# Moving the V gathers of the first and last sequences and splitting the last weight product into three fp32r terms

## The chip, the cores and the metric

One core of a Trainium2 chip runs the whole program. The metric is the device time of one execution in microseconds, the median of three runs. The engines are TensorE (PE; its weight loads are shown as PEld), VectorE (DVE), ScalarE (ACT), GpSimd (POOL) and SyncE (SP), which only issues transfers here.

## What is computed

32 sequences of 32 tokens with 512 features pass four layers, each added to x:

```python
x = x + L0(x)   # a 512x512 weight for each sequence, chosen by its adapter
x = x + L1(x)   # attention: 32 query heads, 8 key heads of 128, 512 cached keys in 16 pages + 32 new
x = x + L2(x)   # a 32x32 weight for each sequence, over its tokens
x = x + L3(x)   # base = x @ W.T, plus a gated sum of low-rank experts (top 2 of 8)
# in L1: q, k, v = x@Wq.T, x@Wk.T, x@Wv.T; rmsnorm and rope on q, k;
#        kc, vc = k_cache[block_table], v_cache[block_table]
#        o = softmax(q k^T * scale, masked) @ v ; out = o @ Wo.T
```

Everything is float32.

## The kernel before

Each engine has its own instruction stream; semaphores order them. A large product is computed in three fp32r terms: ScalarE copies an operand into an fp32r tile (`_hi`), VectorE subtracts that from the original (`_lo`), and TensorE adds up hi x hi, hi x lo and lo x hi in PSUM. The stages follow one another.

**QKV.** 1024 tokens are eight tiles of 128 (`NT`), and the weights of Q and K are ten blocks of 512 columns. A unit is one tile times one block: 12 matmuls (L967), then ScalarE squares, VectorE multiplies with the tables of the rotation (L1282, L1289), POOL adds the two halves and computes the inverse root of the mean square (`units`, L624 to L629, for unit u), ScalarE scales, TensorE transposes (`turn`, L979), ScalarE stages and SP stores. Eight units are an iteration, and there are ten (`ITERS`). POOL's stream is a loop over iterations 0 to 3, then iterations 4 and 5 written out, and then a loop over 6 to 9. In the two that are written out each of the 16 units is followed by one gather (`gather`, L614): an indirect DMA that brings 128 rows of 2 KB of the V cache (256 KB) into `vt`. A group is half of a sequence's V (four key heads) and takes four gathers (`NCH`), so these 16 are groups 0 to 3, the V of sequences 0 and 1. SP loads the K pages of sequence 0 in iteration 4 and those of sequence 1 in iteration 9.

After the 80 units for Q and K come 16 units for V, which SP stores in four parts each (L486) from a ring of four buffers (`V_RING`, wait in L865), and SP loads the first Q and K.

**Attention.** 256 pairs of a sequence and a key head, eight tiles of 32 pairs (`TP`). In slot n TensorE computes the scores of pair n (L1030), transposes the probabilities of pair n - 2 (`turn_probs`, L1045) and multiplies pair n - 3 with V (`values`, L1067). After each four pairs the new keys follow (L1053, L1080). In POOL's stream `new_columns(t, x)` belongs to four pairs: it prepares the new columns (L674), stores a sequence's output and loads its new V (L678, L680), and issues the four gathers of the group three ahead. In the last tile the 16 pairs of the last two sequences (n from 16, `FIRST_LATE`) are divided by their sum on POOL before they are transposed (`normalise`, L702), so TensorE's `turn_probs` waits there for POOL. `late_group(x)` does four such pairs and then calls `new_columns`. Group 62 is fetched by `new_columns(7, 3)`, ahead of pair 16's division, and group 63 by one gather behind the division of pairs 17, 19, 21 and 23. From pair 28 POOL also divides the first output head (L694), once its load has landed.

**Output heads.** 32 heads, three terms each (L1121). ScalarE and VectorE split head and weight (L918, L920, L1406, L1410); POOL divides them ahead of that (L694).

**Last layers.** For eight tiles t: the layer 2 product (L1141), transposes (L1145), ScalarE's copy into `r3t` (L929), the hidden product (L1151), and then the base product with `w3_sb` (`base`, L1157), four plain float32 matmuls of 512 columns for each tile, each recorded as two instructions. Tiles 0 to 5 are computed while VectorE works out the gates (L1434 to L1463). Then TensorE transposes the gated hidden values (L1165), VectorE copies them (L1469), and for each tile TensorE adds the expert product (L1171); `base(6)` and `base(7)` stand ahead of those of their tiles. VectorE adds the residual (L1474) and SP stores (L598).

## Time and profile before

| what | value |
| --- | --- |
| median of three runs | 1236.73 us (1236.55 to 1237.1) |
| the profiled execution | 1238.66 us, span 1237.0 us |
| PE busy | 1165.5 us (94%) |
| DVE busy | 844.2 us (68%) |
| ACT busy | 811.9 us (66%) |
| POOL busy | 717.9 us (58%) |
| mean granted clock of TensorE | 0.992 of full speed |

The busy shares are means over stages with different limits. The times in the rows below are microseconds from the start of the span; a bracket behind a row is the idle time ahead of it and what ended that.

### The profile page before, as it was taken

What the parts mean: (1) busy time and instruction counts of PE and PEld (TensorE: products, weight loads), DVE (VectorE), ACT (ScalarE), POOL (GpSimd) and SP (SyncE); (2) the same over time, 40 slices, a digit from 0 to 9 for tenths busy, and PEclk for the clock granted to TensorE, in tenths of its full rate; (3) what the DMA queues carried; (4) which work ended last, traced back from release to release, by engine and by line L of the source; (5) the groups of instructions that cost most, each with busy time, mean ns of one, the idle gap of its engine ahead of it and who ended that gap; (6) DMA issues with size and microseconds to landing.
All of it is one profiled execution on the core that took longest, in us unless ns stands there. A gap on an engine that the chain in (4) does not pass through costs nothing.

```text
span 1237.0 us, 27562 instructions
## 1 busy us (share of the span) xinstructions
PE 1165.5 (94%) x7914; PEld 1001.0 (81%) x7914; DVE 844.2 (68%) x1861; ACT 811.9 (66%) x1823; POOL 717.9 (58%) x707
## 2 busy tenths in 40 slices
PE   2899998799998999999999999999998799999998
PEld 1467686578877999999999999999997777777763
DVE  5667886588823787777777777777876645555452
ACT  2366776688845888888888888888886622222210
POOL 0366779988820566676676666667666735534200
PEclk9899999999999999999999999999998999999999
DMA  8999757645565899989898989989994677776001
GB/s 339 414 409 366 279 157 233 209 154 156 191 175 145 271 310 331 326 292 331 295 325 301 325 292 317 316 286 309 320 312 139 231 249 252 265 240 185 4 1 68
DMA packets 216288, 312.93 MB, mean 253 GB/s; under 512 B 20420, under 2 KB 176836, under 8 KB 207108
## 3 DMA queue, kind: packets, MB, share of 16 engines
q1 hardware_dynamic: 189090, 224.34, 54.4%
q0 software_dynamic: 26240, 86.79, 20.4%
q10 hardware_dynamic: 866, 0.79, 0.2%
q8 instruction: 32, 0.52, 0.2%
q14 instruction: 60, 0.49, 0.1%
HBM read 265.57 MB, written 46.27 MB: 252 GB/s over the span
## 4 chain that ended last, share of the span: by engine, by line
PE 77%; POOL 7%; issue 4%; DVE 4%; DMA 3%; SPq 3%; ACT 2%; POOLq 0%; ACTq 0%; DVEq 0%
PE o_ps L1067 18%; PE s_ps L1030 16%; PE proj_ps L967 12%; PE acc L1121 12%; PE pt_ps L1045 9%; DMA w_sb<-w 2%; PE o_ps L1080 2%; PE acc L1157 2%; POOL straight L624 2%; PE l_ps L955 2%; POOL vt L614 2%; PE turn_ps L979 2%; DVE wo_lo L1410 2%; POOL rstd L629 2%; POOL meansq L626 1%
## 5 line engine op out<-in xcount | busy, mean ns | idle before, releaser
L614 POOL DMA_INDIRECT vt<-vcache,v_now x256 | 293.4, 1146 | 70.9 <-issue 64.1
L1067 PE MATMUL o_ps<-probs_t,vt 128*128 128x128 f32 x2048 | 271.5, 276 | 0.4 <-issue 0.3
L1373 DVE CUSTOM_DVE_ANT_0 probs<-s_ps,mask 128x544 f32<-128x544 f32 x256 | 184.0, 719 | 110.4 <-issue 108.9
L1067 PEld LDWEIGHTS o_ps<-probs_t,vt 128*128 128x128 f32 x2048 | 249.8, 192 | 0.8 <-issue 0.8
L880 ACT ACTIVATE probs_t<-pt_ps 128x512 f32<-128x512 f32 x256 | 152.1, 594 | 79.2 <-PE pt_ps L1045 78.8
L898 ACT ACTIVATE probs<-probs,low 128x544 f32<-128x544 f32 x256 | 190.4, 744 | 0.0
L1328 DVE TENSOR_TENSOR k_lo<-kt,k_hi 128x544 fp32r<-128x544 f32 x256 | 187.2, 732 | 1.7 <-ACT k_hi L837 1.7
L1030 PE MATMUL s_ps<-k_hi,q_hi 128*128 128x288 f32 (+1 forms) x512 | 169.6, 331 | 2.8 <-DVE low L1373 2.8
L837 ACT ACTIVATE k_hi<-kt 128x544 fp32r<-128x544 f32 x256 | 167.3, 655 | 0.0
L624 POOL TENSOR_TENSOR straight<-straight,crossed 128x512 f32<-128x512 f32 x80 | 113.8, 1422 | 89.4 <-DVE sumsq L1294 88.9
L967 PE MATMUL proj_ps<-w_hi,x1t_hi 128*128 128x512 f32 x384 | 158.3, 412 | 5.1 <-ACT square L868 2.5
L1045 PE MATMUL pt_ps<-const,probs 128*128 128x128 f32 x1024 | 154.2, 273 | 4.2 <-POOL probs L702 4.2
L967 PE MATMUL proj_ps<-w_hi,x1t_lo 128*128 128x512 f32 x384 | 150.6, 392 | 0.0
L967 PE MATMUL proj_ps<-w_lo,x1t_hi 128*128 128x512 f32 x384 | 149.9, 390 | 0.0
L1030 PE MATMUL s_ps<-k_hi,q_lo 128*128 128x288 f32 (+1 forms) x512 | 147.4, 288 | 0.0
L1030 PE MATMUL s_ps<-k_lo,q_hi 128*128 128x288 f32 (+1 forms) x512 | 146.8, 287 | 0.0
L694 POOL TENSOR_TENSOR o_raw<-o_raw,inv_b 128x960 f32<-128x960 f32 (+1 forms) x33 | 90.4, 2766 | 83.9 <-DMA o_raw<-o_scratch 75.6
L674 POOL TENSOR_TENSOR new_p<-probs,small 128x128 f32<-128x128 f32 x60 | 35.2, 586 | 165.6 <-ACT probs L898 165.6
L918 ACT ACTIVATE o_hi<-o_raw 128x1024 fp32r<-128x1024 f32 x32 | 33.9, 1061 | 136.4 <-PE acc L1121 136.4
L1045 PEld LDWEIGHTS pt_ps<-const,probs 128*128 128x128 f32 x1024 | 118.2, 141 | 4.8 <-POOL probs L702 4.8
L784 ACT ACTIVATE rotated<-straight,rstd 128x128 f32<-128x128 f32 x320 | 101.9, 392 | 26.0 <-POOL rstd L629 25.7
L1121 PE MATMUL acc<-wo_hi,o_hi 128*128 128x512 f32 x256 | 102.5, 400 | 10.5 <-DVE wo_lo L1410 10.0
(121 smaller groups left out, 2212.9 us busy)
## 6 DMA issues: line engine op xcount, KB each, us to landing
kt<-kcache SPq DMA_DIRECT2D x512, 128.0 KB
w_sb<-w SPq DMA_DIRECT2D x33, 1024.0 KB, 11.7
w_raw<-wqkv SPq DMA_DIRECT2D x22, 1024.0 KB, 5.8
qk_scratch<-staged SPq DMA_DIRECT2D x80, 256.0 KB, 3.4
q_raw<-qk_scratch SPq DMA_DIRECT2D x32, 512.0 KB
o_scratch<-o_sb POOLq DMA_DIRECT2D x30, 512.0 KB
inv_b<-inv_scratch SPq DMA_DIRECT2D x8, 1920.0 KB, 15.4
o_raw<-o_scratch SPq DMA_DIRECT2D x7, 2048.0 KB, 11.4
```

Of the source, the lines that this page charges most:

```text
L614: pool.indirect_dma_start(vt[:, k, j], None, vcache.rearrange("r (f n) -> (r f) n", f=HALVES), bass.IndirectOffsetOnAxis(ap=v_now[:, c, f ...
L624: pool.tensor_tensor(straight[:, r], straight[:, r], crossed[:, c], ALU.add)\
L837: act.activation(k_hi[:, r].rearrange("d (a b) -> d a b", b=PSIZE), kt[c][:, :, hk * PSIZE:(hk + 1) * PSIZE], ACT.Copy).then_inc(s_khi, 1)
L880: act.activation(probs_t[:, n % 2], pt_ps[n % 2][:, :], ACT.Copy).then_inc(s_ptc, 1)
L898: act.activation(mine, mine, ACT.Exp, bias=low[:, n % 4:n % 4 + 1], scale=-1.0, accum_out=into).then_inc(s_exp, 1)
L967: last = pe.matmul(proj_ps[n % 2][:, :], a[:, k, xs], w[:, c, k], start=(k == 0 and w is w_hi and a is x1t_hi), stop=(k == KC - 1 and a is ...
L1030: last = pe.matmul(scores_ps[:, lo:hi], q[:, c, hk * P:(hk + 1) * P], k[:, r, lo:hi], start=(q is q_hi and k is k_hi), stop=(q is q_lo))
L1045: last = pe.transpose(pt_ps[n % 2][:, j * P:(j + 1) * P], probs[:, n % (2 * PER), j * P:(j + 1) * P], ident)
L1067: last = pe.matmul(o_ps[:, h, 0:P], vt[:, f, j, h * D:(h + 1) * D], probs_t[:, n % 2, j * P:(j + 1) * P], start=(j == 0), stop=False)
L1121: last = pe.matmul(acc[t][:, :], a[:, n % 2, t * P:(t + 1) * P], w[:, n % 2], start=(first and a is o_hi and w is wo_hi), stop=(last_head ...
L1328: dve.tensor_tensor(k_lo[:, r].rearrange("d (a b) -> d a b", b=PSIZE), kt[c][:, :, hk * PSIZE:(hk + 1) * PSIZE], k_hi[:, r].bitcast(F32).r ...
L1373: dve.tensor_tensor_reduce(probs[:, n % (2 * PER)], scores_ps, mask[:, n // HK % 2], -SCALE, 3e38, ALU.add, ALU.min, low[:, n % 4:n % 4 + 1])\
```

## The change

Three edits. (1) POOL's loop runs over all ten QKV iterations without gathers, and the 16 gathers of sequences 0 and 1 follow one another behind it. (2) In the last tile group 62 is no longer fetched by `new_columns(7, 3)`. Its four gathers stand behind the divisions of pairs 16, 17, 18 and 20, and those of group 63 behind pairs 22, 23, 24 and 26 (`FETCH_AT`). (3) The base product uses three fp32r terms: ScalarE makes `w3_hi` and `r3t_hi` by copies, VectorE subtracts for `w3_lo` ahead of its residual sums, POOL subtracts for `r3t_lo`, and `base` issues 12 matmuls of 512 columns for a tile where it had four float32 ones. The new tiles lie over `o_raw` and `inv_b1`, so their writers wait for the last use of those.

```diff
--- before.py
+++ after.py
@@ -125,7 +125,7 @@
     x1_dram = nc.dram_tensor("x1_scratch", (NB * SEQ, HID), F32).ap()
 
     ctx = ExitStack()
-    stage_a, stage_b, stage_c = ExitStack(), ExitStack(), ExitStack()
+    stage_a, stage_b, stage_c, stage_d = (ExitStack() for _ in range(4))
     with ctx:
         def sem(name):
             return ctx.enter_context(nc.semaphore(name))
@@ -264,6 +264,16 @@
         inv_b = [sc("inv_b0", [P, NB, P]), inv_b1]
         acc = [stage_c.enter_context(nc.psum_tensor(f"acc{i}", [P, HID], F32)) for i in range(NT)]
         stage_c.close()
+
+        def sd(name, shape, dt=F32):
+            return stage_d.enter_context(nc.sbuf_tensor(name, shape, dt))
+
+        r3t_hi = sd("r3t_hi", [P, NT, KC, P], F32R)
+        r3t_lo = sd("r3t_lo", [P, NT, KC, P], F32R)
+        sd("gap2", [P, (133504 - 32768) // 4])
+        w3_hi = sd("w3_hi", [P, KC, HID], F32R)
+        w3_lo = sd("w3_lo", [P, KC, HID], F32R)
+        stage_d.close()
 
         def gated_ps(t):
 
@@ -347,6 +357,10 @@
         s_res3 = sem("s_res3")
         s_r3turn = sem("s_r3turn")
         s_r3t = sem("s_r3t")
+        s_w3hi = sem("s_w3hi")
+        s_w3lo = sem("s_w3lo")
+        s_r3hi = sem("s_r3hi")
+        s_r3lo = sem("s_r3lo")
         s_hid = sem("s_hid")
         s_hidc = sem("s_hidc")
         s_gap = sem("s_gap")
@@ -369,6 +383,7 @@
         LAST = PAIRS - TP
         FIRST_LATE = TP - LATE * HK
         TURN_TOTALS = FIRST_LATE + 2
+        FETCH_AT = (0, 1, 2, 4, 6, 7, 8, 10)
 
         def last_sequence(t, n):
 
@@ -628,28 +643,25 @@
                     pool.wait_ge(s_meansq, u + 1)
                     pool.tensor_tensor(rstd[:, r], meansq[:, r], minus_half[:, :], ALU.pow)\
                         .then_inc(s_rstd, 1)
-                    if isinstance(i, int):
-                        b = i - (GROUP_ITERS - 1)
-                        if n == 0:
-                            rows_of(b, b)
-                            pool.wait_ge(s_rows, b + 1)
-                        gather(b, n // NCH, n % NCH)
-
-            with pool.Fori(0, GROUP_ITERS - 1) as i:
+
+            with pool.Fori(0, ITERS) as i:
                 units(i)
             pool.wait_ge(s_index, 1)
             pool.wait_ge(s_x1lo, NT)
             for c in range(2):
                 pool.wait_ge(s_x1out[c], 16 * NT // 2)
-            units(GROUP_ITERS - 1)
-            units(GROUP_ITERS)
-            with pool.Fori(GROUP_ITERS + 1, ITERS) as i:
-                units(i)
+            for b in range(2):
+                rows_of(b, b)
+            pool.wait_ge(s_rows, 2)
+            for b in range(2):
+                for f in range(HALVES):
+                    for j in range(NCH):
+                        gather(b, f, j)
 
             def new_columns(t, x):
                 k, y, z = TP // PER * t + x, x + UNITS_KEPT - 1, x + UNITS_KEPT
                 mine = TP // PER * t + y
-                fetch = not isinstance(mine, int) or UNITS_KEPT <= mine < GROUPS - 1
+                fetch = not isinstance(mine, int) or UNITS_KEPT <= mine < GROUPS - 2
                 rows = z % HALVES == 0 and (not isinstance(mine, int) or mine + 1 < GROUPS)
                 if rows:
                     for f in range(HALVES):
@@ -707,12 +719,13 @@
                 for n in range(x * PER, x * PER + PER):
                     normalise(n)
                     early = n - FIRST_LATE
-                    if early < HK:
-                        if early == 1:
+                    if early in FETCH_AT:
+                        f, j = FETCH_AT.index(early) // NCH, FETCH_AT.index(early) % NCH
+                        if early == FETCH_AT[0]:
                             pool.wait_ge(s_rows, NB)
-                            pool.wait_ge(s_pv, PER * (GROUPS - UNITS_KEPT))
-                        if early % 2 == 1:
-                            gather(1, 1, early // 2)
+                        if j == 0:
+                            pool.wait_ge(s_pv, PER * (GROUPS - UNITS_KEPT - 1 + f))
+                        gather(1, f, j)
                     elif early in (HK + PER, HK + PER + 2):
                         pool.wait_ge(s_oin[0], 64)
                         half = slice(0, NORMED // 2) if early == HK + PER else slice(NORMED // 2, NORMED)
@@ -740,6 +753,12 @@
             with pool.Fori(1, HK // 2) as i:
                 for n in range(HEADS):
                     head(i, n)
+
+            pool.wait_ge(s_olo, HQ)
+            for t in range(NT):
+                pool.wait_ge(s_r3hi, t + 1)
+                pool.tensor_tensor(r3t_lo[:, t], r3t[:, t], r3t_hi[:, t].bitcast(F32), ALU.subtract)\
+                    .then_inc(s_r3lo, 1)
 
 
         @block.scalar
@@ -924,12 +943,23 @@
             with act.Fori(1, HK // 2) as i:
                 for n in range(HEADS):
                     head(i, n)
+            act.wait_ge(s_late, 16 * 4)
+            act.wait_ge(s_onorm, HQ + 1)
+            for k in range(KC):
+                act.activation(w3_hi[:, k], w3_sb[:, k], ACT.Copy).then_inc(s_w3hi, 1)
             for t in range(NT):
                 act.wait_ge(s_r3turn, t + 1)
                 act.activation(r3t[:, t], acc[t][:, :].rearrange("p (c n) -> p c n", c=KC), ACT.Copy)\
                    .then_inc(s_r3t, 1)
+            act.wait_ge(s_olo, HQ)
+            for t in range(2):
+                act.wait_ge(s_r3t, t + 1)
+                act.activation(r3t_hi[:, t], r3t[:, t], ACT.Copy).then_inc(s_r3hi, 1)
             act.wait_ge(s_gap, 1)
             act.activation(gate[:, 1], gate[:, 0], ACT.Exp).then_inc(s_gexp, 1)
+            for t in range(2, NT):
+                act.wait_ge(s_r3t, t + 1)
+                act.activation(r3t_hi[:, t], r3t[:, t], ACT.Copy).then_inc(s_r3hi, 1)
 
 
         @block.tensor
@@ -1153,8 +1183,12 @@
                 last.then_inc(s_hid, 1)
 
             def base(t):
+                pe.wait_ge(s_w3lo, KC)
+                pe.wait_ge(s_r3lo, t + 1)
                 for k in range(KC):
-                    pe.matmul(acc[t][:, :], r3t[:, t, k], w3_sb[:, k], start=(k == 0), stop=False)
+                    for a, w in ((r3t_hi, w3_hi), (r3t_hi, w3_lo), (r3t_lo, w3_hi)):
+                        pe.matmul(acc[t][:, :], a[:, t, k], w[:, k],
+                                  start=(k == 0 and a is r3t_hi and w is w3_hi), stop=False)
 
             for t in range(NT - 2):
                 pe.wait_ge(s_hidc, t + 1)
@@ -1420,6 +1454,10 @@
                 for n in range(HEADS):
                     head(i, n)
             dve.wait_ge(s_late, 16 * 4)
+            for k in range(KC):
+                dve.wait_ge(s_w3hi, k + 1)
+                dve.tensor_tensor(w3_lo[:, k], w3_sb[:, k], w3_hi[:, k].bitcast(F32), ALU.subtract)\
+                   .then_inc(s_w3lo, 1)
             for t in range(NT):
                 dve.wait_ge(s_acc, t + 1)
                 dve.tensor_tensor(res2[:, t], acc[t][:, :], res1[:, t], ALU.add).then_inc(s_res2, 1)
```

## Rows read from the trace of the kernel before

**Rows 1.** The page, part 4: the chain that ended last, by engine.

```profile
PE 77%; POOL 7%; issue 4%; DVE 4%; DMA 3%; SPq 3%; ACT 2%; POOLq 0%; ACTq 0%; DVEq 0%
```

**Rows 2.** Busy time by stretch: us, PE, PEld, DVE, ACT, POOL busy, PEclk, DMA share, GB/s.

```profile
180.00:250.00 70.00, 56.66 (x270) 43.18 (x269) 44.42 (x87) 45.02 (x114) 63.42 (x67) 1.00 0.68 214
...
261.00:348.00 87.00, 87.00 (x436) 72.14 (x435) 73.88 (x133) 73.98 (x188) 76.55 (x82) 1.00 0.54 166
...
347.00:367.00 20.00, 18.40 (x85) 14.90 (x84) 3.43 (x8) 8.81 (x19) 1.01 (x1) 1.00 0.66 175
```

**Rows 3.** POOL's groups from 176 to 252 us: the gathers.

```profile
L614 POOL DMA_INDIRECT vt<-vcache,v_now x16 | 17.2, 1078 | 3.3 <-issue 2.7 <-POOL v_now L608 0.6
```

**Rows 4.** TensorE's timeline in the QKV stage: start us, us, what.

```profile
183.63 0.60 PE L979 MATMUL turn_ps<-const,rotated 128*128 128x128 f32 x4
...
255.48 0.60 PE L979 MATMUL turn_ps<-const,rotated 128*128 128x128 f32 x4
...
277.93 0.60 PE L979 MATMUL turn_ps<-const,rotated 128*128 128x128 f32 x4
```

**Rows 5.** The DMA view from 180 to 247 us: the software queue.

```profile
q0 software_dynamic: 1200, 3.93, 17.8%
```

**Rows 6.** ScalarE's timeline while V is projected.

```profile
376.08 0.60 ACT L868 ACTIVATE square<-proj_ps 128x512 f32<-128x512 f32 x1 [5.10 <-DMA v_scratch<-square]
```

**Rows 7.** POOL's timeline where attention begins.

```profile
400.38 0.50 POOL L674 TENSOR_TENSOR new_p<-probs,small 128x128 f32<-128x128 f32 x1 [52.37 <-ACT probs L898]
```

**Rows 8.** Timeline of the last tile, at pairs 16 to 18.

```profile
935.93 0.16 DVE L1358 RECIPROCAL inverse_late<-total_late 128x1 f32<-128x1 f32 x1 [0.96 <-ACT probs L898]
...
939.62 2.04 POOL L702 TENSOR_TENSOR probs<-probs,inverse_late 128x512 f32<-128x512 f32 x2
...
940.72 1.11 PE L1045 MATMUL pt_ps<-const,probs 128*128 128x128 f32 x4 [2.85 <-POOL probs L702]
```

**Rows 9.** TensorE's first score matmuls of pairs 10, 18 and 31 (chain, then timeline).

```profile
918.96 0.75 PE s_ps L1030 x6
...
936.89 0.37 PE L1030 MATMUL s_ps<-k_hi,q_hi 128*128 128x288 f32 x1
...
977.12 0.40 PE L1030 MATMUL s_ps<-k_hi,q_hi 128*128 128x288 f32 x1
```

**Rows 10.** POOL's timeline in the last tile.

```profile
952.56 0.60 POOL L678 DMA_DIRECT2D o_scratch<-o_sb  x1
...
953.15 0.76 POOL L680 DMA_DIRECT2D vn<-v_scratch  x1
...
961.04 1.04 POOL L702 TENSOR_TENSOR probs<-probs,inverse_late 128x512 f32<-128x512 f32 x1 [1.66 <-DVE inverse_late L1358]
...
962.23 1.31 POOL L614 DMA_INDIRECT vt<-vcache,v_now  x1
...
963.57 0.41 POOL L674 TENSOR_TENSOR new_p<-probs,inverse_late 128x128 f32<-128x128 f32 x1
```

**Rows 11.** VectorE's timeline, two splits of an output head.

```profile
984.26 2.77 DVE L1406 TENSOR_TENSOR o_lo<-o_raw,o_hi 128x1024 fp32r<-128x1024 f32 x1 [4.12 <-ACT wo_hi L920]
...
1163.93 1.23 DVE L1406 TENSOR_TENSOR o_lo<-o_raw,o_hi 128x1024 fp32r<-128x1024 f32 x1 [3.72 <-ACT wo_hi L920]
...
1169.48 1.23 DVE L1406 TENSOR_TENSOR o_lo<-o_raw,o_hi 128x1024 fp32r<-128x1024 f32 x1 [3.72 <-ACT wo_hi L920]
```

**Rows 12.** Timeline of the last layers.

```profile
1174.12 5.48 DVE L1425 TENSOR_TENSOR res<-acc,res 128x512 f32<-128x512 f32 x8 [2.81 <-PE acc L1121]
...
1196.48 20.76 PE L1157 MATMUL acc<-w_sb,r3t 128*128 128x512 f32 x48
...
1198.30 0.21 ACT L932 ACTIVATE gate<-gate 128x8 f32<-128x8 f32 x1 [8.06 <-DVE gate L1439]
...
1201.26 1.70 DVE L1463 SCALAR_TENSOR_TENSOR hid<-hid,picks 128x128 f32<-128x128 f32 x8
...
1217.08 1.04 PE L1165 MATMUL acc<-const,hid 128*128 128x128 f32 x8
```

## The prediction

> **What bounds the kernel now.** I read the chain that ended last first [rows 1]: 77% of it is TensorE's and 7% POOL's, so a gain has to come from a stretch where TensorE waits, or from TensorE's own work. Then I took the stretches of the three edits one by one.
>
> In the QKV stage the busy table by stretch shows two states [rows 2]. From 261 to 348 us TensorE is busy for all of 87.00 us. From 180 to 250 us it is busy for 56.66 of 70, and POOL for 63.42. The second is the stretch with the gathers, 16 of them, 1.078 us each and 3.3 us of idle time ahead of them [rows 3]: 20.5 us of POOL's time. The timeline gives the price on TensorE's side [rows 4]. The transpose of a unit begins at 255.48 and, seven units later, at 277.93, so an undisturbed unit takes 3.21 us. Between 183.63 and 255.48 lie 17 units in 71.85 us, and 17 x 3.21 are 54.5. The gathers cost the path 17.3 us, a little under POOL's 20.5, since POOL had some time to spare in each unit.
>
> In the last tile the timeline shows POOL ahead of TensorE [rows 8]: the inverse of pair 16 is there at 936.09 us, POOL begins to divide at 939.62, because the four gathers of group 62 stand in between, and TensorE begins to transpose at 940.72 after 2.85 us of idle time. Those four transposes then last 1.11 us. The score matmuls show the sum of it [rows 9]: pairs 10 to 18 are eight slots in 17.93 us, 2.24 us each; pairs 18 to 31 are 13 slots in 40.23 us, where 13 x 2.25 are 29.2. So 11.0 us are lost there, and about 0.4 us of them belong to the transposes of the sums, which stay.
>
> In the last layers TensorE is the bound [rows 12]: from 1196.48 to 1217.08 us it does nothing but six tiles of `base`, 3.43 us each. Two more tiles stand later, in series with the rest.
>
> **Part 1, the first gathers.** Removed from the path: 17.3 us, with no other limit to expect, since in the undisturbed stretch TensorE is at its own pace, though that stretch includes the page loads of sequence 1, as iteration 4 includes those of sequence 0 [rows 2]. Added: 16 gathers in a row behind unit 79 and two small copies. At 1.078 us and some 0.2 us of issue they take 20 us of POOL, which does nothing else until the first new columns, so its 52.37 us of idle time ahead of 400.38 cover them [rows 7]. Their data is first wanted by the values of pair 0, one slot or so ahead of that, which leaves 52 - 20 - 3 = 29 us from the last issue.
>
> What is not covered for certain is the DMA side. The software queue took 17.8% of 67 us for 16 gathers [rows 5], 11.9 us of all 16 DMA engines, 0.75 us for one. In their new place, 347 to 367 us on the old clock, the engines are busy for a share of 0.66 already [rows 2], which leaves 6.8 us of 20 free. About 5.1 us of transfer are left over and are done later, among the stores of V. Those stores are on the path: ScalarE already waits up to 5.10 us for them [rows 6]. Bounds of the delay: nothing, if the stores slip in between the gathers, and 5.1 us if all of the excess stands ahead of them; with an idle time as long as that, TensorE could also run some matmuls at the lower clock, as the transposes behind the 2.85 us did (1.11 us, where the ones of the QKV stage took 0.60 for the same four) [rows 4, 8], up to 3 us more. I take 2.5 us, half of the excess, because part of the stores' wait of before was for SP's own late issues and gives way. Part 1: -17.3 + 2.5 = -14.8 us.
>
> The Trainium skill (DMA: Bandwidth & Descriptors, section Queues, rings and completion order) states that each DMA engine serves its queues in turn, a whole packet at a time. By that the stores would not stand behind all gathers but behind one packet each time, and the delay would be nearer to the lower bound; no row of mine shows it.
>
> **Part 2, the last gathers.** Removed: four gathers ahead of pair 16's division. Added: one behind each of eight divisions. On POOL a division takes 1.04 us, a gather with its issue 1.46 (962.08 to 963.54), the new columns 0.41, the store and load of a sequence 0.60 and 0.76 [rows 10]. Pairs 16 to 19 now have four divisions, three gathers and the rest: 4.2 + 4.4 + 1.8 = 10.3 us, against 9.0 us of TensorE's pace and 0.4 for the transposes of the sums. Pairs 20 to 23: 4.2 + 4.4 + 0.4 = 9.0 us, just the pace. Pairs 24 to 27 have two gathers and 7.5 us. The first division can start at 936.1 and is done at 937.2, before TensorE's scores of pair 18 are through (936.89 and about 0.8), so the stall of 2.85 us and the slow matmuls behind it are gone. POOL then falls behind by about 0.9 us in the first four pairs, keeps that through the next, and the new columns of pairs 20 to 23 stand behind the gather of pair 23, as they stood behind one before: another us or so. Of the 10.6 us I leave 2.6 as loss: -8 us. Bounds: all 10.6 if POOL's lag fits into the pipeline's slack, and 4 if the lag is felt twice over (6.6 left).
>
> The waits of this part: the gathers of group 62 wait for values of pair 235, which come in slot 14, before pair 16's turn. Those of group 63 are issued up to pair 26 and wanted in slot 31, with five slots (11 us) for the transfer, beside the load of the first head's inverse. Queued behind a late landing would be the values of pair 28 alone. The load for POOL's head division follows the store of sequence 29, which moves forward with the rest.
>
> **Part 3, the base product.** A head is 24 fp32r matmuls of the same shape in 5.55 us (one split to the next, 1163.93 to 1169.48) [rows 11], so 0.231 us each and 2.77 us for the 12 of a tile, against 3.43. Eight tiles, all on TensorE's path: 8 x 0.66 = 5.3 us. Covers:
> - `w3_hi` on ScalarE, four copies of 0.60 us [rows 6] behind its last head, while TensorE has two heads to go; `w3_lo` on VectorE, four subtractions of 512 columns; the sums of that size take 5.48 / 8 = 0.69 us, so 2.7 us in a gap of 2.81 [rows 12]. If it fails by some tenths, TensorE still has heads to finish and is not late.
> - `r3t_hi` on ScalarE, two of eight before the gates' exponential and six behind it: ScalarE was idle for 8.06 us ahead of 1198.30 [rows 12]. At 0.60 us each [rows 6] the last is done near 1202.
> - `r3t_lo` on POOL, at the 1.04 us of a division of 512 columns [rows 10] up to 1.5: tiles 0 and 1 by 1194, ahead of 1196.48, tile 2 near 1200.5 and one each 1.0 to 1.5 us; TensorE wants tile 2 at 1202.0 and then one each 2.77 us. No wait.
> - the gates on VectorE are ready at 1202.96 [rows 12], and TensorE will want them at 1196.48 + 6 x 2.77 = 1213.1.
>
> Bounds: 5.3 us, and 2 if POOL or VectorE is slowed. VectorE's split of a head took 2.77 us while POOL divided, and 1.23 us with POOL idle [rows 11]. If six subtractions of up to 1.5 us each held up the gates, these would come at about 1212, still ahead of 1213.1. So the sum is the same by the doubled durations as by the plain ones, but only by 1 us.
>
> The Trainium skill (SBUF — State Buffer, section Who interferes with whom) states that a VectorE instruction with two SBUF inputs and a GpSimd instruction that reads SBUF exclude one another: the second to issue blocks until the first is done. The rows of the two splits agree in direction.
>
> **The sum** against the profiled execution, 1238.66 us (its span of 1237.0 and 1.66 around it): -14.8 - 8 - 5.3 = -28.1, so 1210.6. That execution stands 1.9 us above the median of 1236.73, so the median should come to 1208.6 us.
>
> **The rivals.**
> - *The V stores pay* (18%). The gathers push the stores of V back by the whole excess, TensorE idles long enough to lose clock: 5.6 us more, 1214 us. For it: the 5.10 us of ScalarE's wait, in just this place [rows 6]. Against it: the free third of the engines [rows 2].
> - *POOL stays the bound of the last tile* (13%). The divisions are late in each slot of pairs 16 to 24, and only 4 us of 10.6 come back: 1213 us. For it: 10.3 us of POOL against 9.4. Against it: today's largest wait is gone for certain.
> - *The base product gains little* (5%): the subtractions or the gates come late, 2 us instead of 5.3: 1212 us.
> - *The first gathers move nothing* (3%): something else than POOL sets 4.3 us for a unit in iterations 4 and 5, and parts 2 and 3 alone remain: 1223 us. Against it: POOL's 20.5 us and TensorE's 17.3 fit, and iteration 9 has page loads too.
> - *The first V comes late* (3%), on the other side: 16 gathers back to back fill the software queue, or are starved by the stores, and the values of pair 0 wait for them. The data has 29 us from the last issue to its first use, and the sum of all gains is 28 us, so it decides once the last gather lands 57 us after its issue, 77 us for 16, or 4.8 us for one, where a DMA engine's time for one was 0.75 [rows 5]. At 5.4 us each they would land 10 us later still, and the time would be 1247 us.
>
> **How the numbers follow.** The likeliest case, all three gains with small losses, has 58%, at 1208.6 us, with a range of its own from 1204.5 (no delay of the stores, the last tile at 9.5 us) to 1211.5. The rivals up to 1215 hold 36% more. The range of 1203.5 to 1216 leaves out the last two, 6%, and combinations of the first ones. A measurement of this kernel tells a difference from 0.2% (2.5 us) on. All cases but the last are faster by more than that: 0.97; within it: 0; slower: 0.03.
>
> **What would show it.** Right: L979 of units 32 to 48 at 3.2 us each with TensorE busy throughout; 16 rows of L614 behind the last L629; POOL's first new columns near 385.5 us instead of 400.38; pairs 18 to 31 in about 32 us and no idle time over 1.2 us behind L702; L1165 16.6 us after the first L1157. Wrong: an idle time of TensorE or ScalarE of over 6 us on `v_scratch`, waits of L1045 for L702 in each slot, waits of L1157 for `r3t_lo`, or of L1067 for `vt`.

## The result, and the profile after

The changed kernel takes 1217.2 us (median of four runs, 1215.24 to 1219.19) where the kernel before takes 1236.9 us in the same session (four runs, 1236.55 to 1241.18). The ratio is 0.983, with a 95% interval from 0.981 to 0.985: 19.7 us faster. The forecast was 1208.6 us, so the sign is right and the time is 8.6 us longer than forecast. It lies 1.2 us above the range's upper end of 1216; as a share of the 1236.73 us that the forecast started from, that end is 0.983, which is the measured ratio.

The profiled execution took 1219.19 us and its span is 1217.6 us, against 1237.0 us of before. The page's busy row and the chain that ended last, by engine:

```profile
PE 1159.4 (95%) x7946; PEld 1009.8 (83%) x7946; DVE 857.2 (70%) x1865; ACT 818.7 (67%) x1835; POOL 727.7 (60%) x715
...
PE 84%; DVE 4%; issue 4%; DMA 3%; SPq 2%; ACT 2%; POOL 1%; DVEq 0%; ACTq 0%; POOLq 0%
```

Against [rows 1], POOL's share of the chain falls from 7% to 1%, and TensorE's rises from 77% to 84%. So I look for the rest of the gap to the forecast in TensorE's stream, stage by stage.

I cut every span at the same landmarks: the end of layer 0, the last `rstd` of POOL's QKV units, the first score matmul, the first score matmuls of pairs 18 and 31 of the last tile, the first matmul of the output heads, the layer 2 product, the first matmul of `base`, the end. The stages of the two profiled executions, in us:

| stage | before | after | forecast | measured |
| --- | --- | --- | --- | --- |
| start to the end of layer 0 | 154.91 | 158.53 | 0 | +3.6 |
| QKV, to POOL's last `rstd` | 192.08 | 174.60 | -17.3 | -17.5 |
| V projected, to the first score | 43.49 | 48.75 | +2.5 | +5.3 |
| attention to pair 18 | 546.41 | 546.41 | 0 | 0.0 |
| pairs 18 to 31 | 40.23 | 33.99 | -8 | -6.2 |
| last pairs | 12.66 | 12.69 | 0 | 0.0 |
| output heads | 188.93 | 189.81 | 0 | +0.9 |
| layer 2 product, transposes, hidden product | 17.77 | 17.68 | 0 | -0.1 |
| from the first `base` matmul | 40.52 | 35.14 | -5.3 | -5.4 |
| sum | 1237.0 | 1217.6 | -28.1 | -19.4 |

The difference of 8.7 us is 3.6 in the start, which the change doesn't touch, 2.8 in the stage where V is projected, 1.8 in the last tile and 0.9 in the heads, less 0.4 of small gains.

**QKV.** TensorE's timeline of after, the transposes that answer to [rows 4]:

```profile
187.25 0.60 PE L1009 MATMUL turn_ps<-const,rotated 128*128 128x128 f32 x4
...
241.66 0.60 PE L1009 MATMUL turn_ps<-const,rotated 128*128 128x128 f32 x4
```

Between them are 17 units in 54.41 us, 3.20 us each, where they took 71.85 us before.

**The first gathers and V.** POOL's groups of after from 330 to 360 us, then the row of its timeline where attention begins, to be read against [rows 3] and [rows 7]:

```profile
L629 POOL DMA_INDIRECT vt<-vcache,v_now x16 | 15.8, 986 | 4.9 <-issue 4.6 <-POOL v_now L623 0.3
```

```profile
391.76 0.50 POOL L686 TENSOR_TENSOR new_p<-probs,small 128x128 f32<-128x128 f32 x1 [36.68 <-ACT probs L917]
```

The gathers now cost POOL 20.7 us where it has nothing else to do. The first new columns come at 391.76 and not near 385.5: 3.6 us of that is the later start, 2.7 the V stage. ScalarE's timeline, the first long wait for a store of V in before and in after ([rows 6] shows the second one of before):

```profile
361.22 0.60 ACT L868 ACTIVATE square<-proj_ps 128x512 f32<-128x512 f32 x1 [5.76 <-DMA v_scratch<-square]
```

```profile
351.35 0.60 ACT L887 ACTIVATE square<-proj_ps 128x512 f32<-128x512 f32 x1 [9.74 <-DMA v_scratch<-square]
```

TensorE's timeline in the same place, before and then after:

```profile
361.87 0.50 PE L967 MATMUL proj_ps<-w_hi,x1t_hi 128*128 128x512 f32 x1 [1.60 <-ACT square L868]
```

```profile
352.00 0.80 PE L997 MATMUL proj_ps<-w_hi,x1t_hi 128*128 128x512 f32 x1 [5.59 <-ACT square L887]
...
356.86 0.63 PE L997 MATMUL proj_ps<-w_hi,x1t_lo 128*128 128x512 f32 x1
357.29 0.46 PE L997 MATMUL proj_ps<-w_hi,x1t_hi 128*128 128x512 f32 x1
```

And the busy table by stretch (us, PE, PEld, DVE, ACT, POOL, PEclk, DMA share, GB/s), which answers to [rows 2]:

```profile
335.00:345.00 10.00, 10.00 (x48) 8.25 (x47) 2.54 (x4) 5.56 (x12) 7.70 (x8) 1.00 0.93 280
345.00:351.00 6.00, 1.41 (x7) 0.83 (x5) 0.93 (x4) 0.00 (x0) 4.65 (x5) 0.97 1.08 386
351.00:357.00 6.00, 5.00 (x12) 3.98 (x13) 0.00 (x0) 1.19 (x2) 3.17 (x4) 0.50 1.07 355
```

The reader should see three things in a row. The DMA engines go to a share of 1.08 while the 16 gathers run. ScalarE cannot overwrite its staging buffer until a store of V has landed, waits 9.74 us where the same wait was 5.76 us, and TensorE behind it 5.59 us where it was 1.60. Then the granted clock is 0.50, the lower of its two levels, and 13 matmuls take from 352.00 to 357.29 where at the 0.228 us of full clock they would take 3.0: another 2.3 us. TensorE's waits in this stage were 2.5 us in sum before and are 5.6 now, so 3.1 + 2.3 = 5.4 us, which is the stage's loss of 5.3. The DMA view shows the stores' median time from issue to landing, 1.8 us in before (347 to 372 us) and 4.6 and 3.9 us in after (335 to 360 us):

```profile
v_scratch<-square SPq DMA_DIRECT2D x16, 64.0 KB, 1.8
```

```profile
v_scratch<-square SPq DMA_DIRECT2D x16, 64.0 KB, 4.6
...
v_scratch<-table SPq DMA_DIRECT2D x10, 64.0 KB, 3.9
```

**The last tile.** TensorE's timeline of after, against [rows 9]: the first scores of pairs 18 and 31, and the two idle times of over 0.2 us that it named between 940 and 950 us:

```profile
928.29 0.37 PE L1060 MATMUL s_ps<-k_hi,q_hi 128*128 128x288 f32 x1
...
944.51 1.13 PE L1097 MATMUL o_ps<-probs_t,vt 128*128 128x128 f32 x8 [1.25 <-issue]
...
949.18 0.33 PE L1083 MATMUL o_ps<-const,new_p 128*128 128x128 f32 x1 [0.27 <-POOL new_p L686]
...
962.28 0.40 PE L1060 MATMUL s_ps<-k_hi,q_hi 128*128 128x288 f32 x1
```

POOL's timeline where [rows 8] had the stall:

```profile
927.57 1.04 POOL L714 TENSOR_TENSOR probs<-probs,inverse_late 128x512 f32<-128x512 f32 x1 [1.80 <-DVE inverse_late L1392]
928.76 1.31 POOL L629 DMA_INDIRECT vt<-vcache,v_now  x1
930.09 1.05 POOL L714 TENSOR_TENSOR probs<-probs,inverse_late 128x512 f32<-128x512 f32 x1
```

POOL now waits for the first inverse (1.80 us) instead of being late for it, and one gather stands behind each division.

**The last layers.** The timeline of after, all engines, against [rows 12]:

```profile
1157.29 2.49 DVE L1459 TENSOR_TENSOR w_lo<-w_sb,w_hi 128x512 fp32r<-128x512 f32 x4
...
1176.95 2.50 POOL L760 TENSOR_TENSOR r3t_lo<-r3t,r3t_hi 128x512 fp32r<-128x512 f32 x2 [38.00 <-ACT r3t_hi L957]
...
1182.46 0.48 PE L1190 MATMUL acc<-w_hi,r3t_hi 128*128 128x512 f32 x1
...
1185.18 7.59 POOL L760 TENSOR_TENSOR r3t_lo<-r3t,r3t_hi 128x512 fp32r<-128x512 f32 x6 [5.73 <-ACT r3t_hi L962]
...
1189.16 1.12 DVE L1491 TENSOR_TENSOR gate<-gate 128x8 f32<-128x8 f32 x1
...
1193.22 1.70 DVE L1501 SCALAR_TENSOR_TENSOR hid<-hid,picks 128x128 f32<-128x128 f32 x8
...
1199.28 0.93 PE L1199 MATMUL acc<-const,hid 128*128 128x128 f32 x7
```

TensorE does six tiles of `base` from 1182.46 to 1199.28, 16.8 us, and was forecast at 16.6. The gates are ready at 1194.92, 12.5 us behind the first `base` matmul, where it was 6.5 us before; TensorE asks for them 16.8 us behind it.

### The profile page after: what moved, and what is told of

Same layout as the page of the kernel before. It is cut to its first block, busy times and chain, and to the rows that moved or that the text cites. A ratio compares the mean times of both kernels' runs of the same rounds, so it can differ in the third digit from the quotient of the medians.

```text
span 1217.6 us, 27691 instructions
## 1 busy us (share of the span) xinstructions
PE 1159.4 (95%) x7946; PEld 1009.8 (83%) x7946; DVE 857.2 (70%) x1865; ACT 818.7 (67%) x1835; POOL 727.7 (60%) x715
## 4 chain that ended last, share of the span: by engine, by line
PE 84%; DVE 4%; issue 4%; DMA 3%; SPq 2%; ACT 2%; POOL 1%; DVEq 0%; ACTq 0%; POOLq 0%
PE o_ps L1097 18%; PE proj_ps L997 18%; PE s_ps L1060 16%; PE acc L1151 12%; PE pt_ps L1075 9%; PE turn_ps L1009 3%; DMA w_sb<-w 2%; PE o_ps L1110 2%; PE l_ps L985 2%; PE acc L1190 2%; DVE wo_lo L1444 2%; SPq L448 1%; PE acc L1181 1%; PE acc L1205 1%; PE o_ps L1083 1%
## 5 line engine op out<-in xcount | busy, mean ns | idle before, releaser
L639 POOL TENSOR_TENSOR straight<-straight,crossed 128x512 f32<-128x512 f32 x80 | 117.7, 1471 | 97.0 <-DVE sumsq L1328 96.6
L1440 DVE TENSOR_TENSOR o_lo<-o_raw,o_hi 128x1024 fp32r<-128x1024 f32 x32 | 52.2, 1630 | 88.3 <-ACT wo_hi L939 88.3
L1151 PE MATMUL acc<-wo_hi,o_hi 128*128 128x512 f32 x256 | 102.8, 402 | 10.6 <-DVE wo_lo L1444 10.2
```

Of the source, the lines that this page charges most:

```text
L639: pool.tensor_tensor(straight[:, r], straight[:, r], crossed[:, c], ALU.add)\
L1151: last = pe.matmul(acc[t][:, :], a[:, n % 2, t * P:(t + 1) * P], w[:, n % 2], start=(first and a is o_hi and w is wo_hi), stop=(last_head ...
```

## The experiments

### The three parts, one by one

Only the first gathers moved. The core of the edit against the kernel before:

```diff
-            units(GROUP_ITERS - 1)      # each with its gathers
-            units(GROUP_ITERS)
+            with pool.Fori(0, ITERS) as i:
+                units(i)
+            for b in range(2): ... gather(b, f, j)
```

> The kernel before with part 1 alone (the 16 first gathers behind POOL's last QKV unit). Theory A, the gathers fill the DMA engines while the first V stores are due: the QKV stage gives 17.4 us back and the V stage loses 5.2 of them, with one idle time of TensorE near 5.6 us and matmuls at the lower clock behind it, so 12.2 us faster than before, ratio 0.990. Rival B, the loss in the V stage comes from something of the whole changed kernel (its start-up was 3.6 us later in the profiled execution): here the V stage loses 2.5 us or less, as predicted, and the kernel is 15 us faster, ratio 0.988.

Measured: 1225.4 us, ratio 0.9895 (0.9873 to 0.9916). QKV takes 174.69 us, the V stage 49.77, with one wait of TensorE of 6.5 us and matmuls 0.43 us apart behind it, as in the whole change; 6.5 - 2.5 of wait and 2.3 of clock are 6.3, and the stage is 6.3 us longer than before. So the gathers' move alone brings the whole loss of the V stage, and the other two parts have no share in it.

Only the last gathers spread:

```diff
-                        if early % 2 == 1:
-                            gather(1, 1, early // 2)
+                    if early in FETCH_AT:
+                        gather(1, f, j)
```

> The kernel before with part 2 alone (groups 62 and 63 one by one between the divisions). If the parts do not depend on each other, 6.2 us faster, ratio 0.995, with 34.0 us from the first score matmul of pair 18 to that of pair 31 (40.2 before). If the prediction's 8 us were right and the changed kernel lost the rest by the other parts, 32.2 us.

Measured: 1234.1 us, ratio 0.9974 (0.9962 to 0.9985). Pairs 18 to 31 take 33.97 us, just as in the whole change. Against the first profiled execution of before that is 6.3 us; by the medians the part is worth only 3 to 4 us.

Only the base product in three terms:

```diff
-                    pe.matmul(acc[t][:, :], r3t[:, t, k], w3_sb[:, k], ...)
+                    three fp32r terms of r3t_hi, r3t_lo and w3_hi, w3_lo
```

> The kernel before with part 3 alone (the base product in three fp32r terms). 5.4 us faster, ratio 0.9957, all of it between the first matmul of the base product and the end. If the subtraction of W3's low part delayed VectorE's first sums, or another layout of buffers moved the output heads, less than 4.5 us.

Measured: 1233.6 us, ratio 0.9958 (0.9939 to 0.9978), and 35.07 us from the first `base` matmul: 5.4 us, as in the whole change. Its pairs 18 to 31, which it leaves alone, take 37.50 us and not the 40.23 of before. That was the first sign that the profiled execution of before was not typical in this stage; the last experiments below come back to it.

### What the stores of V wait for

The 16 gathers paced: gather number g waits until ScalarE has drained g + 1 more tiles of V.

```diff
                     for j in range(NCH):
+                        pool.wait_ge(s_square, QK_UNITS + (b * HALVES + f) * NCH + j + 1)
                         gather(b, f, j)
```

> The changed kernel, with each of the 16 first gathers waiting for one more V unit of ScalarE, so that they spread over the V stage. Theory A, too many transfers at once: DMA share near 0.8 instead of over 1.0 in the stretch around the first V stores, the idle time of 5.6 us falls under 2 us and the clock stays up, 4 us faster than the changed kernel, near 1211.5 us where the start-up is the common one. Rival C, it is the page loads and late issues of SP, not the gathers, that make the first V stores late: the idle time stays over 4 us. Rival D, gathers anywhere in the V stage cost the same: several smaller waits add up to the same 5 us.

Measured: 1214.1 us, ratio 0.9815 (0.9796 to 0.9834), V stage 46.45. TensorE's timeline, and the busy table behind the wait:

```profile
347.59 0.80 PE L998 MATMUL proj_ps<-w_hi,x1t_hi 128*128 128x512 f32 x1 [2.92 <-ACT square L888]
```

```profile
347.60:353.60 6.00, 6.00 (x14) 4.76 (x15) 0.00 (x0) 1.09 (x2) 1.89 (x2) 0.50 0.80 202
```

The wait is 2.9 us, about the sum of before (2.5), and yet the stage is 3.0 us longer than before: the clock fell, and the 15 matmuls from 347.59 to 353.99 took 6.4 us instead of 3.4. Before had its 2.5 us in two pieces, of which the longest was 1.60 us, and kept the clock. None of the three theories came out whole: the wait halved, as by A, but stayed over 2 us, and the clock did not stay up. The median is 3 us under that of the change, with intervals that overlap.

No gathers at all in that place (small transfers of 4 KB in their stead, so the cached V of the first two sequences is left out):

```diff
-                        gather(b, f, j)
+                        pool.dma_start(vt[:, b * HALVES + f, j, 0:8], vcache[0:P, 0:8])
```

> The changed kernel without the 16 first gathers: in their place POOL clears the buffers of V for sequences 0 and 1 and loads 8 columns of each by a small plain transfer, so the attention output of these two sequences leaves out their cached V. Theory A, the gathers' 4 MB delay the first V stores: the V stage (last inverse root on POOL to first score matmul) falls from 48.8 us to 43.5, as before the change. Rival C, SP's page loads and late issues alone delay them once the QKV stage runs at TensorE's pace: it stays above 46 us.

Measured: 1212.0 us in its one run (before beside it: 1238.7), V stage 43.58, longest wait of TensorE 1.76 us and the clock not lowered. This is the stage of before to a tenth, so without the gathers nothing of the loss of 5.3 us is left. It also shows that waits of some 2.7 us in sum are there without any gather, which led to the next edit.

The page loads of sequence 1 one QKV iteration earlier. They are the other large traffic ahead of the first stores of V, and SP issues them as it issues the stores:

```diff
-                    if isinstance(i, int) and i >= GROUP_ITERS - 1:
+                    if isinstance(i, int) and i in (GROUP_ITERS - 1, GROUP_ITERS):
...
-            for i in range(GROUP_ITERS):
+            for i in range(GROUP_ITERS + 1):
...
-            with sp.Fori(GROUP_ITERS, ITERS - 1) as i:
+            with sp.Fori(GROUP_ITERS + 1, ITERS - 1) as i:
```

> The changed kernel with the K pages of sequence 1 loaded in iteration 5 instead of 9, so that SP and the DMA engines are freer when the V stage begins; the 16 gathers stay back to back. If the queue in front of the first V store is shared between the pages and the gathers (theory A with a part of C), that store lands 3 us or more earlier and the V stage falls from 48.8 us to about 45. If the gathers alone matter, 48 us or more. The two times per run differ by the start-up, some 3.6 us; the V stage in the profile decides.

Measured: 1210.8 us, ratio 0.9777 (0.9755 to 0.9799), V stage 42.93. TensorE's timeline and busy table, with the gathers still back to back:

```profile
344.07 0.50 PE L997 MATMUL proj_ps<-w_hi,x1t_hi 128*128 128x512 f32 x1 [1.77 <-ACT square L887]
```

```profile
345.00:351.00 6.00, 6.00 (x28) 4.94 (x27) 0.00 (x0) 1.77 (x3) 4.51 (x5) 1.00 1.07 354
```

The DMA share of these six microseconds is as high as in after (1.07 against 1.08), and TensorE is busy for all of them at full clock, so a full DMA side alone is not what cost the time. SP's timeline shows what the pages do. In after two page loads of 128 KB follow each store of a unit in iteration 9, 16 in all, and the first store of V is issued at 344.26 us, 11.1 us behind POOL's last `rstd` (333.13). With the pages earlier it is issued at 335.87, 6.9 us behind (329.02):

```profile
343.29 0.93 SPq L414 DMA_DIRECT2D kt<-kcache  x2
344.26 4.20 SPq L501 DMA_DIRECT2D v_scratch<-square  x8
```

```profile
335.87 4.43 SPq L501 DMA_DIRECT2D v_scratch<-square  x7
```

The landing itself is no quicker, as the DMA view with the pages earlier shows from 331 to 356 us (4.6 in after, 4.5 in the second execution below):

```profile
v_scratch<-square SPq DMA_DIRECT2D x16, 64.0 KB, 5.3
```

So the same stores have two delays: the gathers beside them make them land some 2.8 us later, and the pages ahead of them make SP issue the first one some 4 us later.

> The changed kernel with the pages of sequence 1 in iteration 5, again, in five rounds beside the version with the output copy first: 1210.5 us, ratio 0.978. The version with the copy first has to be below this by its gain in the last tile.

The same kernel once more: 1212.0 us, ratio 0.9782 (0.9761 to 0.9804), V stage 44.22. By the medians this is the fastest version, 5 to 6 us under the change as it was made, and it beats both kernels. A third execution of the same V stage, in the kernel with the output copy first below, took 44.77 us there, and in it the clock fell behind a single wait of 2.58 us: 8 matmuls in 3.5 us, 1.7 more than at full clock. Moving the pages makes that loss smaller and rarer and does not exclude it.

Pages earlier and gathers paced, both edits together:

> Both: pages of sequence 1 in iteration 5 and one gather for each V unit. Theory A with a part of C: nothing is left in the way of the V stores, the V stage takes 42 to 43.5 us and the kernel 1210 us. If pacing and pages cure the same wait, no more than the better of the two alone (46.5 us paced).

Measured: 1211.6 us, ratio 0.9786 (0.9763 to 0.9808). The V stage is the shortest of those with gathers, 41.79 us, but the interval covers that of the pages alone: no gain beyond it that these runs can tell.

The kernel before with its pages earlier, nothing else:

> The kernel before with the K pages of sequence 1 in iteration 5. There POOL sets the pace and the transfers have room, and the V stage has no gathers beside it: from 43.5 us to 41.5 to 42.5, so 1 to 2 us faster than before, which can hardly be measured. If pages and gathers are two parts of one queue, the pages are worth far more in the changed kernel (48.8 to 42.9 us) than here; if they add up by themselves, the V stage falls by 5.8 us here too.

Measured: 1234.6 us, ratio 0.9973 (0.9957 to 0.9989), V stage 40.33: 3.2 us, where 1 to 2 were expected. So the pages cost 3.2 us by themselves, though one execution each is thin: the four with the V stage of before took 42.50 to 43.83. SP issues the first store of V 6.9 us behind the last `rstd` here and 10.9 in before, and the landing is 1.8 us in both. On top of the 40.33, the gathers without the pages cost 2.6 and 3.9 us (the two executions with the pages earlier), and the clock that fell where both met 2.3. The sum, 48.4 to 49.7, is what two executions with pages and gathers together show (48.75 and 49.77; a third took 48.33; the 44.77 with the pages earlier are 2.7 of gathers and 1.7 of clock over the 40.33). TensorE's waits add up in the same way: none over 0.15 us here, 2.5 us in before, 2.0 and 3.3 with the gathers alone, and 5.3 to 6.5 with both, then in one piece, behind which the clock fell each time. The stage did not fall by 5.8 here, as it does in the changed kernel: the waits add up by themselves, and the clock comes on top.

### What is left in the last tile

Gathers moved to later divisions, so that POOL has less in the first four pairs:

```diff
-        FETCH_AT = (0, 1, 2, 4, 6, 7, 8, 10)
+        FETCH_AT = (0, 2, 4, 6, 8, 9, 10, 11)
```

> The changed kernel with group 62 behind pairs 16, 18, 20, 22 and group 63 behind pairs 24 to 27. Theory L, POOL's own total is what is left in the last tile: pairs 16 to 19 now need 8.9 us of POOL instead of 10.3, so the 34.0 us of pairs 18 to 31 fall by 1 to 1.5 us, to 32.7. Rival M, VectorE, slowed by POOL's divisions, is what is late (TensorE waited 1.25 us for the values of pair 20, behind VectorE's copy of the output): 33.5 to 34.5 us, no change that can be measured.

Measured: 1217.4 us, ratio 0.9836 (0.9808 to 0.9863), pairs 18 to 31 in 34.93 us, 0.9 longer. TensorE's timeline:

```profile
940.30 1.13 PE L1097 MATMUL o_ps<-probs_t,vt 128*128 128x128 f32 x8 [1.25 <-issue]
...
955.35 0.33 PE L1083 MATMUL o_ps<-const,new_p 128*128 128x128 f32 x1 [1.22 <-POOL new_p L686]
```

The first wait stays as it was, and a second appears where POOL's new columns now stand behind a gather. So POOL's amount of work in the first four pairs is not what is left.

With the pages earlier, VectorE's copy of the output put ahead of the inverse of the next pair:

```diff
-                if late and do_pair and n > FIRST_LATE:
-                    invert(n - 1 - FIRST_LATE)
                 (copies of o_ps)
+                if late and do_pair and n > FIRST_LATE:
+                    invert(n - 1 - FIRST_LATE)
```

> The changed kernel with the pages of sequence 1 in iteration 5, and in the last tile VectorE copies the output out of PSUM ahead of the inverse of the pair before, where it did so behind it. Theory M, VectorE is what is late in slot 23: TensorE's wait of 1.25 us ahead of the values of pair 20 goes, and pairs 18 to 31 take under 33.3 us instead of 34.0. Rival: the division of pair 22 is put off by the copy (0.68 us) and TensorE waits for POOL instead: 34 us or more.

Measured: 1213.6 us, ratio 0.9792 (0.977 to 0.9814), pairs 18 to 31 in 34.69 us, 0.7 longer than with the pages alone. TensorE's timeline, then POOL's:

```profile
936.71 1.13 PE L1097 MATMUL o_ps<-probs_t,vt 128*128 128x128 f32 x8 [1.23 <-issue]
...
942.26 0.33 PE L1083 MATMUL o_ps<-const,new_p 128*128 128x128 f32 x1 [1.16 <-POOL new_p L686]
```

```profile
936.76 1.04 POOL L714 TENSOR_TENSOR probs<-probs,inverse_late 128x512 f32<-128x512 f32 x1 [2.17 <-DVE inverse_late L1392]
```

The wait at the values of pair 20 is still 1.23 us, so the order of copy and inverse isn't its cause; the later inverse only makes POOL wait 2.17 us, and the new columns with it.

The kernel before, unchanged, to see its last tile in a second execution:

> The kernel before, unchanged, in another profiled execution. If the clock behind TensorE's idle time of 2.85 us falls in some executions only, its last tile (first score matmul of pair 18 to that of pair 31) takes 37.5 us here, as in the runs of part 1 and of part 3 alone, or 40.2 us with the clock down. If it takes 40.2 at full clock, the last tile of the kernel before differs from that of those two runs by something else.

Measured: 1238.7 us, pairs 18 to 31 in 37.47 us. Its timeline has the stall of [rows 8] almost to the hundredth, with other transposes behind it, and its busy table has another clock:

```profile
942.90 0.66 PE L1045 MATMUL pt_ps<-const,probs 128*128 128x128 f32 x4 [2.83 <-POOL probs L702]
```

```profile
936.00:946.00 10.00, 7.17 (x65) 6.72 (x64) 4.85 (x17) 5.78 (x14) 7.23 (x8) 1.00 0.47 142
```

The first profiled execution of before in the same place:

```profile
935.00:945.00 10.00, 7.15 (x49) 6.49 (x48) 3.04 (x12) 4.80 (x12) 6.40 (x7) 0.75 0.43 121
```

The idle time is the same (2.83 and 2.85 us), and the stage is 2.8 us longer where the clock fell. All four other executions that keep the old order of gathers (the first part alone, the base product alone, this one, and before with pages earlier) took 37.5 us.

## Why the prediction was right or wrong, step by step

- **The gathers off the QKV path, -17.3: right.** 17.5 us measured, at 3.20 us for a unit. Nothing else took POOL's place as the bound.
- **POOL's idle time covers the gathers: right.** 36.7 us of it are left, the profile shows no wait of TensorE for `vt`, and the rival of the first V coming late is out.
- **The V stores delayed, +2.5: this term was mis-sized, it is +5.3.** The place was right, and that the gathers delay the stores. The wait itself grew by 3.1 us, not far from the 2.5, but the reason given for that size did not hold: SP's late issues did not give way (the first store of V comes 10.9 us behind the last `rstd` in before and 11.1 in after), and the landing grew by 2.8 us on top of them. That the two numbers are close is in part luck. What failed outright was to leave out the clock: the text had it as a bound ("up to 3 us more") and counted nothing, and it cost 2.3. ScalarE's wait of 5.10 us in [rows 6] was not its longest there either; the 5.76 us at 361.22 were. The rival "The V stores pay" had the kind of loss that came, a long idle time with the lower clock behind it, and its sign, a wait of over 6 us on `v_scratch`, came too; its size did not. It stood 5.6 us above the forecast, a loss of 8.1 us, and 5.3 were measured. I had held the free third of the DMA engines against it, and that argument was the wrong one: over the 347 to 367 us of [rows 2] a third was free on average, but the gathers and the first stores fall together in a stretch with a share of 0.93 to 1.08. What counted were the two delays of the first stores, late issue by the pages and slow landing by the gathers, whose waits add up to one idle time of TensorE, behind which the clock fell in each of the three executions that have both.
- **The rule on the queues.** The wait grew by 3.1 us of the 5.1 that had been the upper bound for it. The prediction had read a rule of the Trainium skill (DMA: Bandwidth & Descriptors, section Queues, rings and completion order), that each DMA engine goes round its queues a whole packet at a time, as a word for the lower bound. The stores' landing went from 1.8 to a median of 4.6 and 3.9 us, so the measurement decides against that reading. The turns themselves are shown by no run.
- **The last tile, -8: this term was mis-sized, and more than half of the reason is the profile I read.** Against the one profiled execution it is -6.2. Against the 37.5 us that four other executions of the old order show it is -3.5. The 2.7 between the two were the lower clock behind the 2.85 us stall, which the profile of before had caught and the median need not contain. The step that failed is "the stall of 2.85 us and the slow matmuls behind it are gone", priced at 10.6 as if each run had them.
- **The residue in the last tile.** 34.0 us are left against 29.2 + 0.4. POOL is not the bound there, so that rival is out. The largest wait, 1.25 us, ends with VectorE's copy of `o_ps`. VectorE's timeline of after ahead of it:

```profile
938.58 1.77 DVE L1362 TENSOR_TENSOR k_lo<-kt,k_hi 128x544 fp32r<-128x544 f32 x1
...
941.60 1.35 DVE L1362 TENSOR_TENSOR k_lo<-kt,k_hi 128x544 fp32r<-128x544 f32 x1
...
943.73 0.68 DVE L1387 COPY o_sb<-o_ps 128x512 f32<-128x512 f32 x1
...
944.98 0.72 DVE L1362 TENSOR_TENSOR k_lo<-kt,k_hi 128x544 fp32r<-128x544 f32 x1
```

  The copy ends at 944.41, and the values start at 944.51. The same subtraction that takes 0.72 us alone takes 1.77 and 1.35 us while POOL divides, and the first is 0.72 plus the 1.07 us of the division that POOL begins at 938.68. That TensorE's wait comes from this is argued from these rows, not shown: the two experiments here exclude POOL's amount of work and the order of the copy, and no run takes the divisions off POOL. It stays open.
- **The base product, -5.3: right.** 5.4 us, in the whole change and alone. All covers held, and the one called tight was tight: `r3t_lo` took POOL 1.27 us a tile, VectorE's small product of the gates 1.12 us beside it, and 4.4 us of cover were left where the text had 1 at worst. The Trainium skill (SBUF — State Buffer, section Who interferes with whom) states that a VectorE instruction with two SBUF inputs contends with a GpSimd instruction that reads SBUF. These durations agree with it in direction.
- **What no step spoke of.** Layer 0 took 154.4 to 158.5 us over the profiled executions of all kernels, none of which touches it: 154.91, 155.88 for the kernel before, 158.53 here, 158.25 for the base product alone, 154.40 and 154.85 for one and the same kernel with earlier pages. TensorE's timeline of after has two rows in it that carry most of the 3.6 us:

```profile
21.60 5.96 PE L985 MATMUL l_ps<-w_sb,x0t 128*32 128x512 f32 x32 [21.60 <-DMA w_sb<-w]
...
69.73 0.66 PE L973 MATMUL x1t_ps<-const,x 128*128 128x128 f32 x4 [3.00 <-DVE x L1285]
```

  The first weights come at 21.60 us instead of 20.41, and the wait for `x` is 3.00 instead of 1.20 us, 3.0 us in sum; the mean clock from 60 to 80 us was 0.91 instead of 1.00. The base product alone, whose start is as long, shows the same (21.85, 2.68 and 0.91). The four runs of the changed kernel lie in two pairs, 1215.24 and 1215.75, 1218.65 and 1219.19, and the profiled one is of the upper pair. I take the 3.6 us as variation between executions, since the code up to there is the same; what makes the first load late by a microsecond stays open. The heads' 0.9 is of the same kind: 188.8 to 191.6 us over the executions, with the same longest wait of 5.4 us for `wo_lo` before and after.

By their ratios the three parts alone save 1.05, 0.26 and 0.42%, 1.73% in sum, against 1.70% for the whole: no sign that they hinder one another.

## What to carry to other kernels

A stall can have two prices, its length and what TensorE's clock does behind it. A profile shows one execution, so look for the second price in a second execution before you count it as a gain, and count it as a loss where a change makes one long wait out of several short ones. When transfers are moved into a stretch with room, ask which small transfer there is waited for, and look at its two delays apart: when it is issued, and how long it takes to land. Here the moved gathers made it land late, and taking the large loads out of the way of its issue was worth more (5 to 6 us by the medians) than pacing the gathers (3 us, with intervals that overlap).

## What the runs showed of the hardware

- Of TensorE's clock: the granted clock stayed at 1.00 behind idle times of 1.60, 1.76, 1.77 and 2.17 us in the V stage, and was 0.50 (the lower level) behind 2.58, 2.92, 5.34, 5.59 and 6.46 us there. Behind 2.85 us in the last tile it fell in one execution, and behind the same 2.82 to 2.85 us it stayed up in four. The price was 1.7 to 3.0 us each time.
- The 16 gathers of 128 rows each, issued by POOL back to back, took 1.3 us of POOL each. 16 stores of V beside them landed after a median of 4.6 us, and of 5.3 and 4.5 us in two executions with the pages out of the way; without gathers it was 1.8 us, with the pages late or early.
- The 16 page loads that SP issues among its stores cost no landing time that these runs show, but SP's own time: the first store of V was issued 4 us later with them.
- Beside POOL's subtractions of 1.27 us, VectorE's product of 128x8 gates took 1.12 us, where it took 0.17 in the kernel before, while the reciprocal of the same size took 0.20 us in both.
